# Perceiver block: the first cross attention in float32, with mask and maximum as rows of the score product

**Profile.** The page is one execution under the profiler, slowest core; times in us unless marked ns, Lnnn a source line. Parts: engine busy times, 40 slices in busy tenths (PEclk is TensorE's granted clock), DMA queues, the critical chain, the costliest instruction groups (busy, mean ns, idle before and its releaser), DMA issues. The chain is left out here.

```text
span 2415.8 us, 30246 instructions
## 1 busy us (share of the span) xinstructions
PE 1911.1 (79%) x11015; PEld 967.3 (40%) x11015; DVE 1311.9 (54%) x1874; ACT 959.3 (40%) x1265; POOL 83.0 (3%) x99
## 2 busy tenths in 40 slices
PE   2167978875446947889999999999999999996634
PEld 1133413323334633223544445454455444663422
DVE  3537878876341122334554556554475455894567
ACT  1022217770121102112555535555355553672424
POOL 0012100001011020000000000000000000000000
PEclk7588859997767978999999999999999999997767
DMA  7396840012022421000000000000000000000000
GB/s 301 111 164 120 150 99 28 27 36 66 14 89 96 142 83 61 18 20 24 10 18 10 18 18 10 18 10 18 18 9 18 9 18 1 1 1 13 1 35 18
DMA packets 76416, 116.16 MB, mean 48 GB/s; under 512 B 8535, under 2 KB 64603, under 8 KB 75356
## 3 DMA queue, kind: packets, MB, share of 16 engines
q1 hardware_dynamic: 70216, 89.90, 14.6%
q10 hardware_dynamic: 4544, 20.45, 2.3%
q0 software_dynamic: 1536, 4.20, 0.5%
HBM read 89.15 MB, written 24.90 MB: 47 GB/s over the span
## 5 line engine op out<-in xcount | busy, mean ns | idle before, releaser
L1957 DVE TENSOR_TENSOR a_acc<-a_acc,a_slot 128x1024 f32<-128x1024 f32 x216 | 261.6, 1221 | 351.5 <-ACT a_slot L1872 351.4
L1895 DVE TENSOR_REDUCE a_best_c<-a_duo 128x2 f32<-128x1024 f32 x256 | 301.0, 1220 | 186.2 <-PE a_duo L1727 186.2
L1727 PE MATMUL a_duo<-a_keys,a_query 64*128 64x512 f32 x1024 | 245.1, 598 | 32.0 <-ACT a_value L1834 21.7
L1737 PE MATMUL a_duo<-a_query,a_keys 64*128 64x256 f32 x2048 | 256.0, 389 | 6.1 <-DVE a_duo L1948 5.2
L1881 ACT ACTIVATE a_duo<-a_shift 128x1024 f32<-128x1024 f32 x202 | 208.0, 1030 | 126.1 <-DVE a_best_c L1895 118.0
L1872 ACT ACTIVATE a_slot<-a_duo 128x1024 f32<-128x1024 f32 x224 | 217.2, 1021 | 71.2 <-PE a_duo L1737 71.2
L1699 PE MATMUL a_duo<-a_ctxT,a_wk 128*64 128x512 f32 x1024 | 242.0, 596 | 1.1 <-PEq L1541 1.1
L1704 PE MATMUL a_duo<-a_wv,a_ctxT 128*64 128x512 f32 x1024 | 240.4, 593 | 0.0
L1737 PEld LDWEIGHTS a_duo<-a_query,a_keys 64*128 64x128 f32 x2048 | 187.5, 187 | 109.0 <-issue 83.5
L1751 PE MATMUL a_out<-a_slot,a_value 128*64 128x256 f32 x1792 | 218.7, 386 | 5.3 <-ACT a_slot L1872 5.3
L1367 DVE CUSTOM_DVE_ANT_0 b_junk<-b_duo,b_bias_sb 128x512 bf16<-128x512 f32 x256 | 159.1, 687 | 76.3 <-PE b_duo L1450 76.0
(11 more groups left out here) (353 smaller groups left out, 1855.7 us busy)
## 6 DMA issues: line engine op xcount, KB each, us to landing
a_ctxT<-ctx_t_in SPq DMA_DIRECT2D x32, 512.0 KB, 3.5
lead<-ctx_in ACTq DMA_DIRECT2D x4, 3072.0 KB, 31.1
b_keys<-k SPq DMA_DIRECT2D x96, 128.0 KB, 4.4
e_win<-L_ffn_W_in_in SPq DMA_DIRECT2D x8, 1024.0 KB, 6.4
k<-b_work SPq DMA_DIRECT2D x16, 384.0 KB, 5.3
v<-b_stage SPq DMA_DIRECT2D x16, 272.0 KB, 5.4
b_room<-v SPq DMA_DIRECT2D x8, 544.0 KB, 5.1
m<-mask_1x1xSxS_fk_in ACTq DMA_DIRECT2D x1, 4096.0 KB, 13.6
```

Of the source, the lines that this page charges most:

```text
L1727: mm = pe.matmul(item_duo(t, q)[:, o * CH:(o + 1) * CH], query[rows, g, b * S + q * P:b * S + (q + 1) * P], keys[rows, g, ch * CH:(ch + 1) ...
L1737: mm = pe.matmul(set_duo(turn(b, k), at)[:, o * 512 + i * S:o * 512 + (i + 1) * S], keys[rows, g, k * P:(k + 1) * P], query[rows, g, b * S ...
L1895: dve.tensor_reduce(best_c[:, ch, first + q:first + q + 5:4], item_duo(t, q)[:].rearrange("p (o n) -> p o n", o=2), AX.X, ALU.max).then_in ...
L1957: dve.tensor_tensor(acc[:, at, :], acc[:, at, :], probabilities(b, k, at), ALU.add).then_inc(summed, 1)
```

**Timings so far.**

| | before |
|---|---|
| median of 3 runs, us | 2430.81 |
| lowest to highest, us | 2423.19 to 2433.76 |
| the profiled execution, us | 2417.57 |
| its span, us | 2415.8 |
| mean granted TensorE clock | 0.885 |
| busy TensorE / VectorE / ScalarE / GpSimd, us | 1911.1 / 1311.9 / 959.3 / 83.0 |
| HBM read / written, MB | 89.15 / 24.90 |

**Reference program.**

```python
def _L0_xattn_ref(q, k, v, mask, wq, bq, wk, bk, wv, bv, wo, bo):   # q = layernorm(x), k = v = ctx_1024
    qh = _split_heads(q @ wq + bq)
    kh = _split_heads(k @ wk + bk)
    vh = _split_heads(v @ wv + bv)
    logits = jnp.einsum('bhqd,bhkd->bhqk', qh, kh) * inv_sqrt_dk
    logits = logits + mask * -1000000000.0
    attn = jax.nn.softmax(logits, axis=-1)
    out = jnp.einsum('bhqk,bhkd->bhqd', attn, vh)
    out = out.transpose(0, 2, 1, 3).reshape(q.shape[0], -1, D_MODEL)
    return out @ wo + bo
...
# then a channel attention, a mixture of experts, a second cross attention,
# a self attention and a quantised feed forward layer
```

**Modification.** The layer norm's block also fetches weights and context and fills constants. The queries stay in SBUF in float32, scaled by 0.25; heads sit on four row tiles of 32 rows: 16 rows of depth, row 16 for the mask, row 17 for the maximum. `scale_mask` now runs only where the flag is 0, and the survey is on VectorE inside `short_attention`. The context and mask arrive in transposed copies as well (`ctx_t`, `mask_t`). One list, `order`, fixes the order of the work of all engines: maxima (`quad`) run 18 slots ahead of probabilities (`set`), across batches, and three PSUM buffers of 1024 columns go round.

```diff
...
+class ShortTiles:
+    def __init__(self, c, s, tag):
+        def sb(n, shape, dt=F32):
+            return s.enter_context(c.nc.sbuf_tensor(tag + n, shape, dt))
+        self.ctxT = [sb(f"ctxT{i}", [P, KT, 2 * CH]) for i in range(2)]
+        self.wq, self.wk, self.wv = (sb(n, [P, KT, D]) for n in ("wq", "wk", "wv"))
+        self.bq, self.bk = sb("bq", [P, KT]), sb("bk", [P, KT])
+        self.maskT = sb("maskT", [P, 2 * TPC, S])
+        self.qp, self.kp = sb("qp", [P, B, 4, S]), [sb(f"kp{i}", [P, 4, 2 * CH]) for i in range(2)]
+        self.v = [sb(f"v{i}", [P, 2 * TPC, 16, 17]) for i in range(2)]
+        self.fixed = sb("fixed", [1, 2 * CH])
+        self.ctx_in = [c.sem(f"{tag}ctx_in{i}") for i in range(2)]
+        self.q_w_in, self.k_w_in, self.v_w_in, self.mask_in = (c.sem(tag + n) for n in ("q_w_in", "k_w_in", "v_w_in", "mask_in"))
+        self.consts, self.rows_in = c.sem(tag + "consts"), c.sem(tag + "rows_in")
+    def load(self, sp, a):
+        sp.dma_start(self.wq[:], a["L0_xattn_wq"].rearrange("(k p) n -> p k n", p=P)).then_inc(self.q_w_in, 16)
+        sp.dma_start(self.bq[:], a["L0_xattn_bq"].rearrange("(g p) -> p g", p=P), allow_slow_non_contiguous=True).then_inc(self.q_w_in, 16)
+        self.load_ctx(sp, a["ctx_t"], 0)
+        sp.dma_start(self.wk[:], a["L0_xattn_wk"].rearrange("(k p) n -> p k n", p=P)).then_inc(self.k_w_in, 16)
+        sp.dma_start(self.bk[:], a["L0_xattn_bk"].rearrange("(g p) -> p g", p=P), allow_slow_non_contiguous=True).then_inc(self.k_w_in, 16)
+        sp.dma_start(self.wv[:], a["L0_xattn_wv"].rearrange("(k p) n -> p k n", p=P)).then_inc(self.v_w_in, 16)
+        self.load_ctx(sp, a["ctx_t"], 1)
+        sp.wait_ge(self.consts, 4)
+        for x in range(4):
+            for i in range(2):
+                sp.dma_start(self.kp[i][32 * x + 16:32 * x + 17, :, :],
+                             a["mask_1x1xSxS2_fk1"][0, 0, 0:1, LAST:S2].unsqueeze(1).broadcast_to([1, 4, 2 * CH])).then_inc(self.rows_in, 16)
+            sp.dma_start(self.qp[32 * x + 16:32 * x + 17, :, :, :].rearrange("o b g q -> o b (g q)"),
+                         self.fixed[:].unsqueeze(1).broadcast_to([1, B, 2 * CH])).then_inc(self.rows_in, 16)
+    def fill(self, pool):
+        pool.memset(self.fixed[:], -1.0e9).then_inc(self.consts, 1)
+        pool.memset(self.qp[:], 0.0).then_inc(self.consts, 1)
+        for i in range(2):
+            pool.memset(self.kp[i][:], 1.0).then_inc(self.consts, 1)
+        for i in range(2):
+            pool.memset(self.v[i][:], 1.0).then_inc(self.consts, 1)
+    def load_ctx(self, sp, ctx_t, b):
+        for u in range(2):
+            sp.dma_start(self.ctxT[b % 2][:, :, u * CH:(u + 1) * CH], ctx_t[b, S2 // CH - 2 + u]).then_inc(self.ctx_in[b % 2], 16)
...
+    SLOTS = 16
+    AHEAD = SLOTS + 2
+    PIECE = LAST * D // P // 2
...
+    def projections(b, j):
+        if j == 3 or j == 7:
+            return ("keys", b + 2, j // 4) if b + 2 < B else None
+        if b >= 0 and (j == 11 or j == 15):
+            return ("values", b + 1, j // 4 - 2) if b + 1 < B else None
+        return None
+    order = [("queries", 0, 0), ("queries", 0, 1), ("keys", 0, 0), ("keys", 0, 1), ("values", 0, 0), ("values", 0, 1)]
+    for i in range(AHEAD):
+        order.append(("quad", i // SLOTS, i % SLOTS))
+        if i < SLOTS and projections(-1, i):
+            order.append(projections(-1, i))
+        if i == SLOTS:
+            order.append(("turn", 0, 0))
+    for b in range(B):
+        for j in range(SLOTS):
+            order.append(("set", b, j))
+            if b > 0 or j > 0:
+                order.append(("use", b if j else b - 1, (j - 1) % SLOTS))
+            q = b * SLOTS + j + AHEAD
+            if q < B * SLOTS:
+                order.append(("quad", q // SLOTS, q % SLOTS))
+            if projections(b, j):
+                order.append(projections(b, j))
+            if q % SLOTS == 0 and q <= B * SLOTS:
+                order.append(("turn", q // SLOTS - 1, 0))
+    order.append(("use", B - 1, SLOTS - 1))
+    order.append(("pack", 0, 0))
+    order.append(("pack", 0, 1))
+    pair, freed, count = {}, [], {}
+    def value(kind):
+        count[kind] = count.get(kind, 0) + 1
+        return count[kind]
+    for what in order:
+        kind, b, j = what
+        if kind == "use":
+            continue
+        pair[what] = len(freed)
+        if kind == "quad":
+            freed += [(reduced, value("quad")), (reduced, value("quad"))]
+        elif kind == "set":
+            freed += [(probs, value("set")), (probs, value("set"))]
+        elif kind in ("keys", "values", "queries"):
+            freed.append(({"keys": ku_kept, "values": v_kept, "queries": q_kept}[kind], value(kind)))
+        elif kind == "turn":
+            freed.append((turned_kept, value(kind)))
+        else:
+            freed.append((step, 5))
...
+        def duo(what, i=0):
+            return trio[(pair[what] + i) % 3]
+        def prob_of(b, j, i):
+            return prob[(2 * (b * SLOTS + j) + i) % 4]
...
+            def spread_heads(to, at, source):
+                for x in range(4):
+                    for e in range(2):
+                        sp.dma_start(to(x, e), source(16 * (4 * e + x))).then_inc(at, 16)
+            def spread_keys(b, u):
+                sp.wait_ge(ku_kept, 2 * b + u + 1)
+                if b >= 2:
+                    sp.wait_ge(set_scored, 2 * ((b - 2) * SLOTS + 8 * u + 8))
+                    sp.wait_ge(scored, 2 * ((b - 2) * SLOTS + 8 * u + 8))
+                spread_heads(lambda x, e: kp[b % 2][32 * x:32 * x + 16, e::2, u * CH:(u + 1) * CH], keys_in[b % 2][u],
+                             lambda p: ku[u][p:p + 16, :, :])
+            def put_maxima(b):
+                sp.wait_ge(turned_kept, b + 1)
+                for x in range(4):
+                    sp.dma_start(qp[32 * x + 17:32 * x + 18, b, :, :].rearrange("o g (i q) -> o (g i) q", i=QT),
+                                 negT[8 * x:8 * x + 8, :]).then_inc(max_in[b % 2], 16)
+            sp.wait_ge(q_kept, 2)
+            for b in range(B):
+                spread_heads(lambda x, e: qp[32 * x:32 * x + 16, b, e::2, :], q_in,
+                             lambda p: qu[p:p + 16, :, b * S:(b + 1) * S])
+                if b == 0:
+                    spread_keys(0, 0)
+                    spread_keys(0, 1)
+            sp.dma_start(w.maskT[:], a["mask_t"][LAST:S2].rearrange("(t p) q -> p t q", p=P)).then_inc(w.mask_in, 16)
+            spread_keys(1, 0)
+            spread_keys(1, 1)
+            for part_of in range(3):
+                sp.wait_ge(cut, 8)
+                sp.dma_start(qs.ap()[part_of].rearrange("(g p) n -> p g n", p=P), parts[:, part_of]).then_inc(q_stored, 16)
+            put_maxima(0)
+            for b in range(B):
+                if b + 2 < B:
+                    sp.wait_ge(v_kept, 2 * b + 2)
+                    w.load_ctx(sp, a["ctx_t"], b + 2)
+                if b > 0:
+                    sp.wait_ge(o_kept, 2 * b)
+                    sp.dma_start(o_rows.ap()[b - 1], out_sb[(b - 1) % 2][:]).then_inc(o_out[(b - 1) % 2], 16)
+                if b + 2 < B:
+                    spread_keys(b + 2, 0)
+                if b + 1 < B:
+                    put_maxima(b + 1)
+                if b + 2 < B:
+                    spread_keys(b + 2, 1)
+            sp.wait_ge(o_kept, 2 * B)
+            sp.dma_start(o_rows.ap()[B - 1], out_sb[(B - 1) % 2][:]).then_inc(o_out[(B - 1) % 2], 16)
+            for i in range(2):
+                sp.wait_ge(o_out[i], 32)
+            sp.wait_ge(q_stored, 48)
...
+            def load_piece(n):
+                if n >= 2:
+                    pool.wait_ge(seen, n - 1)
+                if n < 8:
+                    source = a["ctx_1024"][n // 2, n % 2 * (LAST // 2):(n % 2 + 1) * (LAST // 2)].rearrange("(p t) c -> p (t c)", p=P)
+                else:
+                    source = a["mask_1x1xSxS2_fk1"][0, 0, (n - 8) * P:(n - 7) * P, 0:LAST]
+                pool.dma_start(lead[n % 2][:], source).then_inc(piece_in[n % 2], 16)
+            load_piece(0)
+            load_piece(1)
+            pool.wait_ge(q_kept, 2)
+            for g in range(KT):
+                pool.tensor_copy(parts[:, 0, g, :], qu[:, g, :]).then_inc(cut, 1)
+                pool.wait_ge(cut, 4 * g + 1)
+                pool.tensor_tensor(rest[:], qu[:, g, :], parts[:, 0, g, :], ALU.subtract).then_inc(cut, 1)
+                pool.wait_ge(cut, 4 * g + 2)
+                pool.tensor_copy(parts[:, 1, g, :], rest[:]).then_inc(cut, 1)
+                pool.wait_ge(cut, 4 * g + 3)
+                pool.tensor_tensor(parts[:, 2, g, :], rest[:], parts[:, 1, g, :], ALU.subtract).then_inc(cut, 1)
+                pool.wait_ge(cut, 4 * g + 4)
+            for n in range(2, 10):
+                load_piece(n)
...
+            def room(what, i=0):
+                u = pair[what] + i
+                if u >= 3:
+                    pe.wait_ge(*freed[u - 3])
...
```

(199 more changed lines are left out.)

544 lines of the change are left out of this document (115 added, 429 removed).

**Outcome.** New time over old: 0.9416, so faster.

| | before | after |
|---|---|---|
| median, us | 2427.39 | 2285.23 |
| lowest to highest, us | 2423.19 to 2433.76 | 2279.31 to 2294.61 |
| span of the profiled execution, us | 2415.8 | 2279.9 |
| mean granted TensorE clock | 0.885 | 0.919 |
| first product for the maxima starts, us | 149.6 | 47.2 |

The ratio is 0.9416, 95% interval 0.9373 to 0.9459: the kernel is 142 us faster. The spans differ by 135.9 us, and by 418.1 us into the new trace 135.4 of them are there: everything behind the first cross attention is unchanged.

What follows compares the result with a forecast made beforehand. VectorE was taken to bound both old passes. The front's terms summed to 374 us against 541; with 4 us given back and the tail unchanged, 2431 - 163 = 2268 us; predicted 2266 us, range 2225 to 2310.

Steps and rivals of the forecast that it cites:

- The start: Front before the first quad: layer norm, then 24 transfers spreading queries and keys at 0.9 us of issue; 55 us.
- The overlapped slot: Maxima and probabilities together: two reductions plus one matmul latency, 3.5 us a slot, 46 slots, 161 us.
- TensorE should fit: In overlapped slots: TensorE's work fits; eight matmuls took 1.99 us in two row tiles, 0.63 in four column tiles.
- the 32-row tiles run side by side: Score matmuls in the front: small row tiles work at once, as rows with two row tiles at once suggested.
- maxima alone: Front before the overlap: 18 slots of maxima without probabilities, 2.6 us each, 47 us.
- The mask as a row: Old probabilities pass: 128 mask additions on VectorE, 150.3 us, would go.
- VectorE bounded both old passes: Old maxima and probabilities passes: VectorE sets their time, while TensorE and ScalarE wait for it.
- The survey: Ten looks at 3072 numbers on VectorE, 33 us; eight of them among the overlapped slots add 26 us.
- projections and waits: Between slots of the front: twelve projections and four waits for the maxima, 30 us.
- The end: Close of the front: 18 slots of probabilities alone, 47 us, then the verdict and output, 8 us.
- The skipped stage: Mask stage that is skipped: it gets longer and gives back 4 us of the gain.
- The rival: Front: 32-row tiles run serially, clock at half, some 8 us of TensorE per slot, kernel 2490 us; slower given 0.02.

**Why the prediction was right, and which term was too small.**

**The main cause.** The kernel is 142 us faster (2427 to 2285, ratio 0.9416, 0.9373 to 0.9459) mostly because work that stood in series ahead of the first scores went away or behind them: the first product started at 47.2 us instead of 149.6. That is 102 of the 136 us by which the spans of the two traces differ. The two passes themselves went from 392 to 357 us. With the survey alone put back ahead of the scores the first product moved to 96.6 us, 49 later, and the kernel took 2309 us, 28 more by the ratios and by the traces, as the passes without the survey's looks got 21 us shorter. The other 53 of the 102 us (the waits for weights, the cutting of queries and keys, the mask, the keys' way through DRAM) are read from the two traces; no run puts these back one by one. How the 34 us of the passes divide isn't shown either.

**The start.** The prediction put the first maxima at 55 us, by a layer norm and 24 transfers of 0.9 us issue. They came at 47.2 us. An issue took 0.67 us (16.07 us for 24), and the first product needs only the first 16 of the 24 transfers: the last were issued up to 50.7 us. Against that, the layer norm ended 6 us later than before. The way was right in the main, the size 8 us too high.

**The overlapped slot.** This is the step that failed. A slot is one set of maxima (scores, two reductions on VectorE) together with one set of probabilities (scores in two halves, exponentials, product with the values). The prediction took two reductions and one matmul latency, 3.5 us, on the ground that TensorE should fit. The slot took 4.50 us, and the 46 overlapped slots are 46 us longer than the sum had them. With three buffers the second half of the probabilities' scores must wait for the first reduction, and in TensorE's queue the product with the values and the next maxima's scores stand behind that half: in the trace they start 1.06 and 2.05 us after it. The chain is maxima matmul 1.17, reduction 1.22, second half 1.06, values 0.99: 4.44 of 4.50 us. With the halves issued together on four row tiles, which takes about 1 us of TensorE's work out of a slot, a slot took 4.61 us and the kernel 2294 us, no gain. With the product with the values moved between the halves the slot fell to 4.30 us and the stretch with maxima got 14 us shorter, but 20 us were lost in the slots of probabilities alone (3.24 instead of 2.15 us), and the kernel took 2289 us. The claim that the 32-row tiles run side by side, by contrast, held: eight maxima instructions of 512 columns took 1.14 us on four tiles, where eight on two tiles of 64 rows take 1.99 in a later layer. The Trainium skill ("TensorEngine Tiling (Array Packing)", Theoretical Speedup) gives up to 2 times for a small dimension of at most 64 and up to 4 times for one of at most 32. The step from two tiles to four agrees with it; no run here has one tile. What such a speedup is worth to the kernel is another question.

**What the overlap was worth.** Per slot, nothing: maxima alone take 2.27 us, probabilities alone 2.15, both overlapped 4.50. With the batches' passes run one after the other the kernel took 2310 us, 24 us more. Its trace has the waits that the other pass had covered: 17.2 us of TensorE for the rows of maxima (5.7 in the changed kernel), 11.2 us for the last maxima of each batch and 7.9 us for a late context load, and a granted clock of 0.52 for 9 us behind one of them.

**The mask as a row.** The prediction named 150 of 331 us of VectorE's work in the old passes as mask additions that would go. Put back into the new kernel, they cost 49 us (2338 us), as VectorE was idle in 45% of the overlapped stretch anyway. The prediction's reading that VectorE bounded both old passes was also too strong: TensorE was busy 164 of 200 us in the first of them and 160 of 191 in the second, VectorE 161 and 154. In the new kernel TensorE is the engine that has to be served, busy 228 of 254 us in the overlapped stretch.

**The survey.** The prediction gave 26 us to eight looks (reductions of the survey) among the overlapped slots, nearly their full 3.3 us each. With looks of two numbers instead of 3072 the kernel was 23 us faster (2264 us, an interval of some 10 to 35), which looks like a hit. By the traces it was too much: seven looks stood there and cost 13 us, the three behind them 4 us, and 3 us of the difference lie in later layers. A look costs time although VectorE was idle in 45% of the stretch, as it delays the reduction that TensorE waits for (a slot with one took 5.53 us); and the granted clock between 250 and 350 us was 0.93 with the looks and 1.00 without.

**The projections and the end.** The 30 us for projections and waits held roughly: a projection adds 2.3 us to a slot, and at the last batch 7 us pass between the turned maxima and the scores that need them, 3.7 of them filled by a projection. The end, from the last maximum to the output, took 51 us against 55. The skipped stage grew by 1.3 us, not 4. By stretches the forecast was 55, 47, 217 and 55 us (start, maxima alone, overlapped with looks and projections, end); the trace has 47.2, 51.8, 254.2 and 51.4, in sum 404.6 against 374. The overlapped stretch alone was 37 us too short; 7 us were made up by the other three, by luck, as none of their errors has to do with it. From median to median the kernel gained 142 us where 163 were forecast (between the two traces 136), and the forecast of 2266 us was 19 too low. The rival, in which 32-row tiles run one after the other at half the clock, did not come: the clock was 0.94 in the overlapped stretch.

**What to carry to other kernels.**

When several engines share a ring of buffers, don't add busy times: follow one buffer through a whole round, with every instruction that stands in between in the queues of the engines that fill and empty it, and divide by the work done in it. Ask what overlapping two phases would fill: here 2.27 and 2.15 us became 4.50, and the overlap gained only waits, 24 us, while the serial preparation in front, in which TensorE had been busy 33 of 150 us, gave 102 us. Work hidden on an idle engine is free only if nothing that another engine waits for stands behind it.

**What the runs showed of the hardware.**

A VectorE instruction stood still beside GpSimd's fills. A tensor_scalar of 8 numbers a partition, 0.17 us before the change, took 5.50 us while GpSimd filled the constants, and ended 0.04 us after the last fill (5.46 to 5.78 us in the traces of the six variants):

```profile
7.20 6.95 POOL L1016 MEMSET b_kp<- 128x4096 f32 x2
...
12.39 5.50 DVE L114 TENSOR_SCALAR n_var<-n_mv 128x8 f32<-128x8 f32 x1
...
14.10 3.75 POOL L1018 MEMSET b_v<- 128x2176 f32 x2
...
17.92 0.21 ACT L142 ACTIVATE n_std<-n_var 128x8 f32<-128x8 f32 x1 [13.78 <-DVE n_var L114]
```

The eight instructions of batch statistics just before it ran beside the same fills at their usual 411 ns each. The Trainium skill ("SBUF — State Buffer", SBUF: two separate sides) says that VectorE and GpSimd share a pair of ports that is held by one of them for a whole instruction while the other is blocked, and that VectorE takes it in its two-port modes. The trace fits this, though it doesn't show in which mode the instruction ran. It adds one thing: the wait outlasted the fill that was running at 12.39 us and both that followed it. The layer norm ended 6 us later than in the kernel before, 5.3 of them by this wait. No run here moved the fills away, so what they cost the kernel isn't shown.
